# Attention with half of the probabilities kept whole: f32 value products in two column tiles, heads of alternating query halves

## The edit

Half 0 of the queries keeps split probabilities, half 1 takes the f32 probabilities whole. Steps alternate between the halves (even steps half 0, odd steps half 1), and each half has six buffers of its own instead of eight shared ones. GpSimd subtracts for the eight tiles of half 0, VectorE for none. For half 1 the values with their ones are the stationary operand (128 x 64, f32) and the probabilities stream, 512 columns; even and odd key tiles write to partitions 0 to 63 and 64 to 127 of one bank. VectorE copies this bank to SBUF, and four f32 matmuls against two stacked identities add the two parts and turn them. Value products are issued for four tiles at once: half 0 in steps 9 and 1, half 1 in steps 12 and 4 (the later ones in the next head). Some work moves to other steps and banks, some setup tensors share memory with `context`, and the load of `W_QR` comes after those of the feed-forward weights.

```diff
-    NRING = 8
-    RUSES = NSTEP // NRING
-    LAG = 4
+    NRING = 6
+    GROUP = 4
+    FW = 2 * DC
...
-    TILES, TILES_FIRST_BATCH, TILES_LAST_HEAD = (7,), (3, 7, 11), tuple(range(1, NSTEP - 3, 2))
...
-        c_full = sb("c_full", [P, NT, DC])
+        c_full = [sb(f"c_full{i}", [P, NT, FW]) for i in range(2)]
...
-        prob = sb("prob", [P, NRING, HALF])
+        prob = sb("prob", [P, 2 * NRING, HALF])
...
+        wqr = context[0][0:W, 0:4, :].rearrange("p j (h d) -> p (j h) d", d=P)
...
-                    for u in range(NSTEP):
-                        r = u % NRING
-                        if u not in vector_tiles(b, h):
-                            pool.wait_ge(prob_ready, NSTEP * n + u + 1)
-                            for part in (slice(0, HALF // 2), slice(HALF // 2, HALF)):
-                                low = pool.tensor_tensor(prob_lo[:, r, part], prob[:, r, part], prob_hi[:, r, part], ALU.subtract)
-                            low.then_inc(prob_lo_gpsimd, 1)
+                    for u in range(0, NSTEP, 2):
+                        r = split_tile(n, u) % NRING
+                        pool.wait_ge(prob_ready, NSTEP * n + u + 1)
+                        for k in range(2):
+                            part = slice(k * HALF // 2, (k + 1) * HALF // 2)
+                            low = pool.tensor_tensor(prob_lo[:, r, part], prob[:, r, part], prob_hi[:, r, part], ALU.subtract)
+                        low.then_inc(prob_lo_ready, 1)
...
+            def exponentials(n, u):
+                if u % 2:
+                    tile, ring, used = whole_tile(n, u), NRING, whole_used
+                else:
+                    tile, ring, used = split_tile(n, u), 0, split_used
+                if tile >= NRING:
+                    act.wait_ge(used, tile - NRING + 1)
+                nc.scalar.activation(prob[:, ring + tile % NRING, :], scores_ps[u % 2][:, :], ACT.Exp).then_inc(prob_ready, 1)
...
-            def probabilities_low(n, u):
-                dve.wait_ge(prob_ready, NSTEP * n + u + 1)
-                r = u % NRING
-                nc.vector.tensor_tensor(prob_lo[:, r, :], prob[:, r, :], prob_hi[:, r, :], ALU.subtract).then_inc(prob_lo_vector, 1)
-
...
+            def move_context(n):
+
+                dve.wait_ge(whole_used, NT * (n + 1))
+                nc.vector.tensor_copy(ctx_t[:, :], values_ps[1][:, :]).then_inc(ctx_moved, 1)
+
+            def normalize_whole(n, h, par):
+
+                chain_h.begin(dve, n)
+                chain_h.n = 1
+                dve.wait_ge(ctx_turned, n + 1)
+                acc = values_ps[1][:, 0:4 * FW].rearrange("p (s c) -> p s c", c=FW)
+                chain_h.link(nc.vector.reciprocal(row_sum_inv[:, 1, :], acc[:, :, DC]))
+                nc.vector.tensor_tensor(context[par][:, 4:8, h * DC:(h + 1) * DC], acc[:, :, 0:DC],
+                                        row_sum_inv[:, 1, :].unsqueeze(2).to_broadcast([P, 4, DC]),
+                                        ALU.mult).then_inc(values_used[1], 1)
...
             def score(n, h, u, par):
-                half, t = u // NT, u % NT
+                half, t = u % 2, u // 2
...
+            def split_values(b, h, first, par):
+
                 n = b * H + h
...
+                if first == 0:
+                    pe.wait_ge(values_used[0], n + 1)
+                pe.wait_ge(prob_lo_ready, NT * n + first + GROUP)
+                for t in range(first, first + GROUP):
+                    r = (NT * n + t) % NRING
+                    for s in range(4):
+                        blk, to = slice(s * P, (s + 1) * P), values_ps[0][:, s * CW:(s + 1) * CW]
+                        mm(to, prob_hi[:, r, blk], cval[par][:, t, 0:CW], start=(t == 0 and s == 0), stop=False,
+                           skip_group_check=True)
+                        last = mm(to, prob_lo[:, r, blk], cval[par][:, t, 0:CW], start=False, stop=(t == NT - 1),
+                                  skip_group_check=True)
+                    last.then_inc(split_used, 1)
+
+            def whole_values(b, h, first, par):
+
+                n = b * H + h
+                if first == 0:
+                    pe.wait_ge(values_used[1], n + 1)
+                pe.wait_ge(prob_ready, NSTEP * n + 2 * (first + GROUP))
+                for t in range(first, first + GROUP):
+                    k, r = t % 2, NRING + (NT * n + t) % NRING
+                    mm(values_ps[1][k * FW:(k + 1) * FW, :], c_full[par][:, t, :], prob[:, r, :],
+                       start=(t < 2), stop=(t >= NT - 2)).then_inc(whole_used, 1)
+
+            def turn_values(n):
+                pe.wait_ge(ctx_moved, n + 1)
+                for k in range(4):
+                    last = mm(values_ps[1][:, k * FW:k * FW + W], ctx_t[:, k * P:(k + 1) * P], both_halves[:, :], start=True, stop=True)
+                last.then_inc(ctx_turned, 1)
...
-                        if u % 2:
-                            for v in (u - LAG - 1, u - LAG):
-                                if v >= 0:
-                                    values(b, h, v, par)
-                                elif not (isinstance(b, int) and b == 0 and h == 0):
-                                    values(*((b, h - 1) if h > 0 else (b - 1, H - 1)), NSTEP + v, par if h > 0 else nxt)
+                        if u in (1, 4) and not (isinstance(b, int) and b == 0 and h == 0):
+                            head = (b, h - 1) if h > 0 else (b - 1, H - 1)
+                            (split_values if u == 1 else whole_values)(*head, GROUP, par if h > 0 else nxt)
+                        if u == 8 and not (isinstance(b, int) and b == 0 and h == 0):
+                            turn_values(n - 1)
+                        if u == 9:
+                            split_values(b, h, 0, par)
+                        if u == 12:
+                            whole_values(b, h, 0, par)
```

More of the change, by code:

```diff
@@ L259, in mla_fp4_ffn_kernel @@
         scores_ready, prob_ready = sem("scores_ready"), sem("prob_ready")
-        prob_lo_gpsimd, prob_lo_vector = sem("prob_lo_gpsimd"), sem("prob_lo_vector")
-        prob_used = [sem(f"prob_used{i}") for i in range(NRING)]
+        prob_lo_ready = sem("prob_lo_ready")
+        split_used, whole_used = sem("split_used"), sem("whole_used")
+        ctx_moved, ctx_turned = sem("ctx_moved"), sem("ctx_turned")
         values_used = [sem(f"values_used{i}") for i in range(2)]
@@ L276, in mla_fp4_ffn_kernel @@
         N_DOWN_W, N_UP_W, N_FFN_W = 10, 10, 5
-        N_CONSTS = 13
+        N_CONSTS = 20
         W_TURNED = 3 * DC + 2
@@ L359, in tile_of, with split_tile, whole_tile @@
             return bb, j, b * H + h - NT - back
[L361 to L374, removed]
+        def split_tile(n, u):
+            return n * NT + u // 2
+        def whole_tile(n, u):
+            return n * NT + u // 2
         def in_stage(b, h, stage):
@@ L418, in _ @@
             load(up_w_loaded, wuv[DC:DC + 1, :], row(b_UV))
[L419 to L423, removed]
             load(up_w_loaded, wo[:, :, :], W_O.rearrange("(h p) n -> p h n", p=P))
@@ L432, in _ @@
             load(ffn_w_loaded, wdown_raw[:, :], w_down)
+            sp.wait_ge(consts_ready, N_CONSTS)
+            for k in range(2):
+                at = slice(k * LAT + DC, (k + 1) * LAT)
+                load(up_w_loaded, wqr[0:DC, :, at], W_QR.rearrange("r (h d) -> r h d", h=H))
+                load(up_w_loaded, wqr[DC:W, :, at], row(b_QR).rearrange("a (h d) -> a h d", h=H))
             for signal, n in ((down_w_loaded, N_DOWN_W), (up_w_loaded, N_UP_W), (ffn_w_loaded, N_FFN_W)):
@@ L508, in _ @@
             load_x(1)
-            for s in range(6):
+            for s in range(5):
                 load_kk(0, s)
@@ L612, in kk_high @@
                 rows = GROUPS[s // 3][1] * W
-                nc.scalar.copy(stage_hi[s % 2][0:rows, :], kk_bank[s % 2][0:rows, :]).then_inc(kk_hi_ready, 1)
+                nc.scalar.copy(stage_hi[s % 2][0:rows, :], kk_bank[s % 3][0:rows, :]).then_inc(kk_hi_ready, 1)
             def kk_low(b, s):
@@ L617, in kk_low @@
                 rows = GROUPS[s // 3][1] * W
-                nc.scalar.copy(stage_lo[s % 2][0:rows, :], kk_bank[s % 2][0:rows, :]).then_inc(kk_lo_ready, 1)
+                nc.scalar.copy(stage_lo[s % 2][0:rows, :], kk_bank[s % 3][0:rows, :]).then_inc(kk_lo_ready, 1)
             def shift_high(n):
@@ L670, in batch @@
                             kk_low(*kk_slot(b, h, u - 1))
-                        if u == 0 and not last:
+                        if u == 5 and not last:
+                            if h == 3:
+                                keys_high(b + 1, nxt, 0, values_ps[0])
                             if h == 4:
[L673 to L676, removed]
+                                cq_high(b + 1, nxt, 0, values_ps[0])
+                        if u == 3 and in_stage(b, h, 1):
                             copy_context_t(i, STEADY[0])
@@ L764, in _ @@
```

(118 more changed lines are left out.)

38 lines of the change are left out of this document (16 added, 22 removed).

## The computation

```python
c_q = h_t @ W_DQ + b_DQ
c_kv = h_t @ W_DKV + b_DKV
...
scores = jnp.einsum('bhsd,bhtd->bhst', q, k) * scale
attn = jax.nn.softmax(scores, axis=-1)
o = jnp.einsum('bhst,bhtd->bhsd', attn, v_c)
o = o.transpose(0, 2, 1, 3).reshape(b, s, N_HEADS * D_K)
return o @ W_O + b_O
```

## Where the time went without the edit

| | |
|---|---|
| time, median of 3 runs | 1532.53 us (1532.18 to 1538.15) |
| profiled execution: time, span | 1543.57 us, 1541.7 us |
| busy in the span: TensorE, VectorE, ScalarE, GpSimd | 1317.2, 1320.6, 1044.0, 1260.7 us |
| chain that ended last, by engine | VectorE 42%, TensorE 27%, GpSimd 11%, issue 11%, ScalarE 5% |
| busy from 820 to 1180 us: TensorE, VectorE, ScalarE, GpSimd | 319.37, 331.82, 265.16, 326.22 us of 360 |
| granted TensorE clock, 820 to 1180 us, share of full speed | 0.95 |

### One profiled run, no edit

One profiled execution on the slowest core, in us unless ns is written; L12 is line 12 of the kernel. 1 busy time (PEld: TensorE's weight loads), 2 busy tenths in 40 slices (PEclk: granted clock), 3 DMA queues, 4 the chain that ended last, 5 costly groups with the idle time before them and its releaser, 6 DMA issues.

```text
span 1541.7 us, 37082 instructions
## 1 busy us (share of the span) xinstructions
PE 1317.2 (85%) x12241; PEld 923.9 (60%) x12241; DVE 1320.6 (86%) x3515; ACT 1044.0 (68%) x2195; POOL 1260.7 (82%) x1973
## 2 busy tenths in 40 slices
PE   6488878889888988888888889888988898988786
PEld 4256556566666666666666666656656566666554
DVE  3168767999999899998999889998999899999886
ACT  3368768777777767776777767777777677666511
POOL 3059889998999889997999788988999799999700
PEclk7679989999999999998999999999999999899965
DMA  2210021002100121002110021001110021000000
GB/s 70 68 41 16 17 56 44 9 17 70 45 20 19 31 60 42 5 23 60 40 30 23 21 56 51 12 23 47 51 33 9 7 70 51 12 9 8 12 14 13
DMA packets 58675, 50.40 MB, mean 33 GB/s; under 512 B 15621, under 2 KB 43078, under 8 KB 58488
## 3 DMA queue, kind: packets, MB, share of 16 engines
q1 hardware_dynamic: 58488, 48.03, 11.6%
HBM read 10.04 MB, written 4.19 MB: 9 GB/s over the span
## 4 chain that ended last, share of the span: by engine, by line
DVE 42%; PE 27%; POOL 11%; issue 11%; ACT 5%; SPq 3%; DMA 1%; ACTq 0%; DVEq 0%; POOLq 0%
DVE pair_max L842 11%; POOL prob_lo L551 10%; PE rowmax_ps L1254 6%; PE scores_ps L1270 5%; DVE prob_lo L849 4%; PE values_ps L1287 2%; PE values_ps L1289 2%; DVE xq L339 2%; DVE quant_x L330 2%; DVE quant_x L335 2%; DVE ctx_sum L863 2%; DVE quant_x L325 2%; PE values_ps L1314 2%; ACT prob L663 2%; DVE quant_x L306 2%
## 5 line engine op out<-in xcount | busy, mean ns | idle before, releaser
L551 POOL TENSOR_TENSOR prob_lo<-prob 128x256 f16<-128x256 f32 x1878 | 1202.5, 674 | 175.9 <-ACT prob L663 174.3
L663 ACT ACTIVATE prob<-scores_ps 128x512 f32<-128x512 f32 x1024 | 608.7, 600 | 248.2 <-PE scores_ps L1270 246.6
L1270 PE MATMUL scores_ps<-cq,kk 100*128 100x512 f32 x1024 | 530.7, 519 | 6.8 <-DMA cq<-shift_lo 5.2
L842 DVE CUSTOM_DVE_ANT_0 pair_max<-rowmax_ps,above 128x512 f32<-128x512 f32 x512 | 346.2, 676 | 123.8 <-PE rowmax_ps L1254 84.7
L1287 PE MATMUL values_ps<-cval,prob 128*128 128x65 f16 x4096 | 349.1, 198 | 44.1 <-DVE prob_lo L849 40.4
L1287 PEld LDWEIGHTS values_ps<-cval,prob 128*128 128x128 bf16 x4096 | 283.6, 100 | 169.8 <-issue 126.5
L1289 PE MATMUL values_ps<-cval,prob_lo 128*128 128x65 f16 x4096 | 343.8, 197 | 0.0
L604 ACT ACTIVATE above<-rowmax_ps 128x512 f32<-128x512 f32 x512 | 305.0, 596 | 10.3 <-PE rowmax_ps L1254 10.3
L1289 PEld LDWEIGHTS values_ps<-cval,prob_lo 128*128 128x128 f16 x4096 | 286.3, 100 | 0.8
L1254 PE MATMUL rowmax_ps<-kk,cq 98*128 98x512 f32 x512 | 233.7, 456 | 56.2 <-DVE row_max L842 55.3
L1270 PEld LDWEIGHTS scores_ps<-cq,kk 100*128 100x128 f32 x1024 | 203.6, 199 | 55.0 <-issue 15.2
(11 more groups left out here) (224 smaller groups left out, 1902.4 us busy)
## 6 DMA issues: line engine op xcount, KB each, us to landing
kk<-stage_hi SPq DMA_DIRECT2D x128, 66.0 KB
kk<-stage_hi SPq DMA_DIRECT2D x128, 64.0 KB
kk<-stage_lo SPq DMA_DIRECT2D x128, 64.0 KB
kk_diff<-stage_hi SPq DMA_DIRECT2D x64, 66.0 KB
x_in<-in_L_attn_h_t_dram SPq DMA_DIRECT2D x8, 512.0 KB, 4.8
x_res<-in_L_attn_h_t_dram SPq DMA_DIRECT2D x64, 64.0 KB, 1.9
out_dram<-y SPq DMA_DIRECT2D x64, 64.0 KB
cq<-cq SPq DMA_DIRECT2D x8, 392.0 KB
```

Of the source, the lines that this page charges most:

```text
L551: low = pool.tensor_tensor(prob_lo[:, r, part], prob[:, r, part], prob_hi[:, r, part], ALU.subtract)
L663: nc.scalar.activation(prob[:, r, :], scores_ps[u % 2][:, :], ACT.Exp).then_inc(prob_ready, 1)
L842: nc.vector.tensor_tensor_reduce(out=pair_max[:, :], in0=rowmax_ps[1][:, :], in1=above[:, j % 2, :], scale=1.0, scalar=LOWEST, op0=ALU.add ...
L1270: mm(to[:, :], kk[h][:, t * P:(t + 1) * P], cq[par][h % 2][:, cols(half)], start=True, stop=True)\
```

## Timing with the edit

Change in run time: +1.5%.

The changed kernel took 1560.85 us (median of 4 runs, 1549.74 to 1562.64) beside 1534.69 us for the kernel before: a ratio of 1.0154, 95% interval 1.0100 to 1.0208. It is slower by about 26 us, between 1 and 2%.

What follows compares the result with a forecast made beforehand. VectorE was taken as the limit: of 2.85 us a head saved there, 1.6 us was to show, times 62 heads about 98 us, less a few for the later weight load, giving 1435 us, range 1375 to 1550.

Steps and rivals of the forecast that it cites:

- VectorE and GpSimd: GpSimd subtracts eight tiles a head instead of fifteen, nine tenths busy to about a half; VectorE needs some 17.3 us a head.
- The stretching of VectorE's operations: Short SBUF operations take longer while GpSimd works, about 4 us a head; about 2 us of it should go.
- The column tiles: In half 1's f32 products the two column tiles run side by side, 3.4 us a head against 6.8, held likelier.
- The step that failed: VectorE needs 2.85 us a head less, of which 1.6 us shows: about 98 us over 62 heads.
- A term mis-sized: On TensorE, half 1's f32 products (3.4 us) and turn back replace about 2 us of matmuls: 1.8 us a head more work.
- The bursts: TensorE works in bursts of four tiles, ScalarE and pair maxima run dry; only 1.6 of VectorE's 2.85 us shows.
- The named way to the other side: Column tiles run one after the other, TensorE gains 5 us of work, limits at about 22.6 us a head: near 1585 us.

## Review

### Why the prediction was wrong

The prediction was a gain of about 100 us to 1435 us, with VectorE as the limit; the kernel became 26 us slower, 1560.85 against 1534.69 us.

**The main cause.** TensorE became the limit. Its busy time rose from 19.5 to 21.0 us a head while a head takes 22.3 us, and the 2.6 us that VectorE was relieved of turned into waiting: ahead of the pair maxima it idles 70.4 us of 360, before 17.1. With the products of half 1 made one-pass (their low parts and row sums left out), and nothing else moved, the kernel took 1429.69 us. With them as in the change, what was left of TensorE's idle time decided the sign: 1.3 us a head, about half of it in one place. The old order multiplied two tiles in step 11, between the turn of the feed-forward layer's hidden tile and the wait for ScalarE's copy of it; the new groups left that place empty, and the waits for this copy rose from 2.8 to 20.0 us of the 720 us from 460 to 1180 us. Moving one call into step 11 gave 1540.67 us, within 0.3% of the kernel before, and groups of two tiles, which fill that place and others, gave 1524.14 us, 1.1% faster than it.

**VectorE and GpSimd: right.** The prediction took VectorE down to 17.3 us a head and GpSimd to about a half; measured are 17.6 us and 49% of the stretch from 820 to 1180 us (176.20 of 360 us). The stretching of VectorE's operations by a busy GpSimd was right in kind and near in size: with seven subtractions a head put back on GpSimd alone, on a tile that nobody reads, VectorE was at 19.4 us a head.

**The column tiles: right.** Two passes of 512 columns held TensorE for 0.86 us over the whole array, and four products in two tiles for 1.86 us instead of 3.44. On the Trainium skill's page "TensorEngine Tiling (Array Packing)", section "Key Properties", different tiles can run weight loads and matmuls in parallel; the trace agrees, with 3.44 over 1.86, a factor of 1.85.

**The step that failed: the gain was counted on VectorE, and TensorE was not summed from the table.** The prediction held that TensorE would gain 1.8 us a head and that this would merely hide some of VectorE's 2.85 us. TensorE's own total was already in the table: 319.37 us busy of 360, about 19.4 us a head. Adding even the predicted 1.8 us gives 21.2 us, a rough floor far above VectorE's 17.3 and only 0.6 us under the 21.8 us of a head then: at most some 40 us of gain, with no wait left at all. The forecast of 98 us was beyond that floor. What the runs showed in its place: TensorE busy for 21.0 of 22.3 us a head in the changed kernel, and for 21.3 of 21.8 us with the value products grouped by two, which left it 0.5 us of idle time. The forecast time was nearly reached, at 1429.69 us, only where the one-pass products brought TensorE's busy time in the span to 1281.0 us, under the 1317.2 of the kernel before; that this is close to 1435 us is chance, for the prediction had TensorE gain work.

**A term mis-sized.** The eight f32 products and the turn cost two times 1.86 us and 0.8 us, 4.5 us a head, against about 2 us for the 64 matmuls that they replace: 2.5 us more, not 1.8. The turn was about twice what the prediction left for it, 0.8 us for 0.4. TensorE's busy time rose by only 1.5 us a head. Its clock was granted at 0.99 instead of 0.95 in the steady part, which by an estimate from these shares gives back 0.8 us of 19.5; no run shows that part by itself.

**The bursts: wrong in kind.** The prediction feared that bursts of four would run ScalarE and the pair maxima dry. VectorE's pair maxima do wait more, but behind a TensorE that is 92% busy. Halving the longest bursts, those of the f32 products, without filling step 11 gave 1569.52 us, no gain. What the grouping cost, as far as the runs show, was work to do during TensorE's own waits.

**The named way to the other side.** It was that the tiles run one after the other, TensorE becomes the limit, and the time is near 1585 us. TensorE did become the limit, but with the tiles side by side. The 22.6 us a head of that other way, after a gain of 5, put TensorE at 17.6 us before the change, a figure that no row shows; the table's 19.4 and 5 make 24.4. From 17.6, the predicted gain of 1.8 us leads to 19.4, well under the 21.8 us of a head; from the table's 19.4 it does not.

What stays open: the 17 us between the moved call and the groups of two. The traces point to step 15, where the groups of two put two tiles of half 0 between the turn of the feed-forward layer's input and the wait for its copy in step 0. These waits took 9.2 us from 460 to 1180 us in the changed kernel and 6.6 us with the moved call, and are gone with the groups of two. But that call was not moved alone, and the bursts of half 0 were not halved with steps 11 and 15 empty, so a gain from shorter bursts of half 0 is not excluded.

### What to carry to other kernels

When work moves from one nearly full engine to another nearly full one, write down the sum of each engine after the change, from measured busy times, and take the largest as a floor, before any relief is counted as a gain. On an engine that works in order, short independent pieces of work also fill the time between handing a tile over and needing it back; before gathering them into groups, look for the wait that each piece stood in front of, and leave one there.

### What the runs showed of the hardware

A busy GpSimd cost much less time when TensorE set the pace: the same seven extra subtractions a head cost 81 us with the lighter products and 23 us with the f32 ones.

How far a short operation of VectorE was stretched did not follow GpSimd's busy share alone. The same 128x8 operation took 541 ns before the change, with GpSimd busy for 91% of the stretch from 820 to 1180 us, and 165 ns where GpSimd is idle. It took 474 ns in the changed kernel, with GpSimd at 49%, but 266 ns with one call moved and GpSimd at 50%, and 412 ns with GpSimd's load put back to 87%. The last two:

```profile
L307 DVE TENSOR_SCALAR quant_x<-quant_x 128x8 f32<-128x8 f32 x17 | 4.5, 266 | 0.0
...
L310 DVE TENSOR_SCALAR quant_x<-quant_x 128x8 f32<-128x8 f32 x16 | 6.6, 412 | 0.0
```

So one such row says little about the load as a whole; VectorE's sum over a head, 17.6 us and 19.4 us with the load put back, says more.

Splitting a group of f32 products in column tiles had a price: four in a row held TensorE for 1.86 us, two in a row for 1.00 us, and with all groups of four halved its busy time in the span rose from 1429.6 to 1443.9 us.
